# The low part of the gate and up weights on GpSimd: eight operations of 352 columns in four LSTM steps, in place of two of 1,408 columns in two steps

### What does this kernel compute?

```python
def step(carry, x_t):                      # 16 steps, one after the other
    x = x_t
    for l, (w_ih, w_hh, bias) in enumerate(layer_params):      # two layers
        h, c = carry[l]
        gates = x @ w_ih.T + h @ w_hh.T + bias
        i_g, f_g, g_g, o_g = jnp.split(gates, 4, axis=-1)
        c = jnp.exp(f_g) * c + jnp.exp(i_g) * jnp.tanh(g_g)
        h = jax.nn.sigmoid(o_g) * jnp.tanh(c)
        x = h
...
gate = fp4_linear(x, w_gate)               # both operands quantized in blocks of 16
y = fp4_linear(x, w_up)
h = jax.nn.silu(gate) * y
return fp4_linear(h, w_down)
```

### What does the change do?

`weights_low` makes a quarter of one half's difference at a time, and has two calls in each of the steps 11, 12, 13 and 14. In an odd step the first call is ahead of `rows_scaled` and the second between `rows_scaled` and `skip`. In an even step both are behind the two inverse roots and ahead of `low_xq`. TensorE waits for all eight.

```diff
+LOW = 4
...
-            def weights_low(cc):
-                pool.wait_ge(gu_high, cc + 1)
-                pool.tensor_tensor(gu_parts[:, 1, cc], wgu_t[:, cc], gu_parts[:, 0, cc].bitcast(F32), ALU.subtract
-                                   ).then_inc(gu_low, 1)
+            def weights_low(cc, part):
+                if part == 0:
+                    pool.wait_ge(gu_high, cc + 1)
+                n = 2 * INNER // LOW
+                a_, b_ = part * n, part * n + n
+                pool.tensor_tensor(gu_parts[:, 1, cc, a_:b_], wgu_t[:, cc, a_:b_],
+                                   gu_parts[:, 0, cc, a_:b_].bitcast(F32), ALU.subtract).then_inc(gu_low, 1)
...
                 if t % 2 == 0:
                     inverse_root(t // 2 - 2, 1)
-                if t in (11, 13):
-                    weights_low((t - 11) // 2)
+                if 11 <= t < 15:
+                    weights_low((t - 11) // 2, 2 * ((t - 11) % 2))
                 if t >= 5 and t % 2:
                     rows_scaled((t - 5) // 2)
+                if 11 <= t < 15:
+                    weights_low((t - 11) // 2, 2 * ((t - 11) % 2) + 1)
                 if t % 2:
                     skip((t - 3) // 2)
                 if t >= 6 and t % 2 == 0:
                     low_xq(t // 2 - 3)
...
-                        e.wait_ge(gu_low, 2)
+                        e.wait_ge(gu_low, 2 * LOW)
```

### Where does the old version spend its time?

One profiled execution on the slowest core, in us unless ns is written; L12 is line 12 of the kernel. 1 busy time (PEld: TensorE's weight loads), 2 busy tenths in 40 slices (PEclk: granted clock), 3 DMA queues, 4 the chain that ended last, 5 costly groups with the idle time before them and its releaser, 6 DMA issues.

```text
span 487.9 us, 5630 instructions
## 1 busy us (share of the span) xinstructions
PE 452.7 (93%) x1946; PEld 293.6 (60%) x1946; DVE 375.2 (77%) x692; ACT 184.3 (38%) x382; POOL 200.1 (41%) x196
## 2 busy tenths in 40 slices
PE   4889999999978999899899999999998999699997
PEld 3778888888864445678677323333323333488874
DVE  2569999969898888575389866888888876767882
ACT  1122433232722130343401245565565465444332
POOL 1354556637522331178552224343344412156541
PEclk9999999999999999789799999999999999799999
DMA  8999999744059000001000000000000000000000
GB/s 314 423 421 422 419 425 370 289 173 169 0 221 441 33 1 2 0 0 44 0 1 1 0 2 0 2 0 1 1 1 1 0 0 2 0 1 11 22 23 32
DMA packets 8139, 52.08 MB, mean 107 GB/s; under 512 B 936, under 2 KB 1968, under 8 KB 2992
## 3 DMA queue, kind: packets, MB, share of 16 engines
q1 hardware_dynamic: 8112, 51.74, 26.4%
HBM read 50.69 MB, written 1.05 MB: 106 GB/s over the span
## 4 chain that ended last, share of the span: by engine, by line
PE 41%; DVE 17%; ACT 5%; POOL 4%; issue 2%; DVEq 0%; POOLq 0%; ACTq 0%
PE ps L1491 11%; PE ps L1587 8%; PE ps L1690 7%; PE ps L1778 6%; PE ps L1811 4%; DVE pooled L1229 2%; DVE pooled L1227 2%; ACT pooled L742 2%; DVE cst L1231 1%; DVE hrow L1239 1%; DVE bst L983 1%; DVE attw L1222 1%; POOL rs L398 1%; POOL h L452 1%; DVE arena L1217 1%
## 5 line engine op out<-in xcount | busy, mean ns | idle before, releaser
L1527 PE MATMUL ps<-arena 128*128 128x256 f32 x512 | 114.1, 385 | 9.1 <-DMA arena<-in_x 9.1
L1527 PEld LDWEIGHTS ps<-arena 128*128 128x128 f32 x512 | 98.4, 193 | 23.9 <-DMA arena<-in_x 10.3
L406 POOL TENSOR_TENSOR arena<-arena,pooled 128x2048 f32<-128x2048 f32 x16 | 58.9, 3683 | 64.5 <-DVE pooled L1050 64.5
L1690 PE MATMUL ps<-arena,h0T 128*64 128x512 f32 x248 | 59.3, 601 | 3.5 <-ACT h0T L747 3.5
L648 ACT ACTIVATE arena<-arena 128x2048 f32<-128x2048 f32 x16 | 30.6, 1912 | 84.4 <-POOL arena L406 84.4
L1045 DVE TENSOR_REDUCE pooled<-arena 128x128 f32<-128x2048 f32 x16 | 36.5, 2281 | 19.1 <-DMA arena<-in_xg 19.1
L1491 PE MATMUL ps<-xtp,arena 128*128 128x512 f32 x96 | 41.8, 593 | 0.8 <-ACT xtp L626 0.8
L1587 PE MATMUL ps<-high,x_high_low 128*128 128x512 f32 x128 | 41.1, 434 | 0.0
L1048 DVE TENSOR_REDUCE pooled<-arena 128x128 f32<-128x2048 f32 x16 | 36.5, 2278 | 4.1 <-PE ps L1491 4.1
L1057 DVE TENSOR_REDUCE pooled<-arena 128x128 f32<-128x2048 f32 x16 | 36.4, 2281 | 1.4 <-ACT arena L648 1.4
L397 POOL TENSOR_SCALAR rs<-mv 128x1 f32<-128x1 f32 (+2 forms) x25 | 6.7, 266 | 70.8 <-DVE mv L987 70.8
(11 more groups left out here) (170 smaller groups left out, 753.6 us busy)
## 6 DMA issues: line engine op xcount, KB each, us to landing
arena<-in_xg SPq DMA_DIRECT2D x16, 1024.0 KB, 15.6
arena<-in_x SPq DMA_DIRECT2D x15, 1024.0 KB, 13.7
arena<-in_lstm_w SPq DMA_DIRECT2D x1, 4096.0 KB, 22.8
arena<-in_convw SPq DMA_DIRECT2D x3, 1024.0 KB, 16.9
arena<-in_experts SPq DMA_DIRECT2D x1, 2048.0 KB, 9.3
arena<-in_w_gu SPq DMA_DIRECT2D x1, 1408.0 KB, 11.6
params<-in_params SPq DMA_DIRECT2D x1, 1038.0 KB, 26.0
arena<-in_convw SPq DMA_DIRECT2D x2, 512.0 KB, 6.1
```

What stands on the lines that cost most here:

```text
L406: pool.tensor_tensor(xg[n % XG], xg[n % XG], bc(mean[:, c % 2, cc * CR + r0:cc * CR + r0 + P].unsqueeze(2), [P, P, BS]), ALU.subtract).the ...
L1527: ins = e.matmul(ps[:, 2 * (c % 2) + o, 0:CR], convw[:, k, cc, o * P:(o + 1) * P], xin[:, k // 4, k % 4, cc], start=(k == 0 and cc == 0), ...
L1690: ins = e.matmul(ps[u * SEQ:(u + 1) * SEQ, bank], src[:, cc], lstm_w[:, w, cc, u], start=(start and cc == 0), stop=(stop and cc == DC - 1))
```

### What were the times without the change?

| what | value |
|---|---|
| median time of 3 runs | 491.0 us |
| time of the profiled execution | 490.02 us |
| its span in the profile | 487.9 us |
| mean granted TensorE clock | 0.976 of full speed |
| TensorE busy | 452.7 us, 93% of the span |
| VectorE busy | 375.2 us, 77% |
| GpSimd busy | 200.1 us, 41% |
| the two L487 operations (low part), start and duration | 369.16 us, 3.18 us; 385.45 us, 3.30 us |
| L775 (high part, ScalarE), two of them | 1.38 us each, 363.5 and 382.9 us |
| GpSimd's L398, L493 ahead of the second L487 | 384.23 us for 0.56, 384.76 us for 0.73 |
| `skip` (L479) and `rows_scaled` (L483) in the chain of waits from 340 to 420 us | 3.5% and 3.1% |
| GpSimd operations of 128 x 304 (L468) between 355 and 400 us | 0.70 us each |

### What was expected?

The prediction took the LSTM loop to bound steps 11 to 15, by TensorE's matmuls or VectorE's chain through GpSimd. Its terms, 1.5 + 0.5 - 0.1 = 1.9 us, gave 489.1 us of 491.0, range 487.6 to 490.8.

### Did it help?

The edit hardly moved the run time (-0.42%).

The kernel after takes 0.9958 of the time before, 95% interval 0.9941 to 0.9974: 488.79 us median against 490.22 us (22 runs each). The medians differ by 1.43 us, the means by 1.97 us (490.29 and 488.32 us), and the ratio says some 2.1 us (0.0042 of 490.22 us). The profiled executions took 490.02 and 488.23 us, their spans are 487.9 and 486.2 us.

The account below looks back on a forecast made before the run.

Parts of the forecast that it names:

- Step 11 gives 1.5 us: Step 11: VectorE regains about 2.4 us of stall, 0.8 us go back through the later skip; counted as 1.5 us.
- The end of step 12 and step 13 give 0.5 us: End of step 12 and step 13: much of the stall stays, another piece precedes step 13's skip; counted as 0.5 us.
- A piece is 0.81 us: GpSimd's subtraction cut in four: each piece, bounding a VectorE stall, estimated at 0.81 us (3.18 to 3.30 us over four).
- In step 15 two new pieces cost nothing or 0.1 us: Step 15: two new pieces fall on a cell covered by TensorE's matmuls; nothing, or 0.1 us lost.
- The way to the other side: LSTM loop: total stall stays near 6 us, two later skips add 1.6 us, 492.6 us; slower by over 0.2%: chance 0.07.
- my account: Steps 11 to 15: VectorE makes no progress while GpSimd runs a 1,408-column subtraction, 2.7 and 3.0 us of stall.

### Why was the prediction right, and which of its terms were not?

**Main cause.** While GpSimd runs a subtraction of the gate and up weights, VectorE's cell operations on values in SBUF that start behind it are held to its end. Before, one such operation of 0.28 us took 2.98 us in step 11 and another 3.27 us in step 13. With the subtractions cut into pieces of 352 columns and spread, the one in step 11 takes 0.73 us. The stretch from TensorE's turn (transpose) of layer 0's state in step 11 to the first gate and up product fell from 44.16 to 42.63 us, 1.53 us. The kernels between show what it is made of. With the four pieces of a half together, one behind another, the stretch took 43.41 us: cutting gave 0.75 us. With the pieces spread over the four steps and none ahead of a skip it took 40.95 us: spreading gave 2.46 us more. The change has a piece ahead of the skip in steps 11 and 13, and that took 1.68 us back. With GpSimd subtracting only 16 columns of each half, and TensorE reading the high part in the place of the low part (so that kernel leaves the low part out of the product), the stretch took 40.33 us: the two subtractions had cost 3.83 us. The Trainium skill (SBUF — State Buffer, Who interferes with whom) says that a VectorE instruction with two SBUF inputs contends with a GpSimd instruction that reads SBUF, and that the later one is blocked for the whole of the other. For the subtractions the traces agree: each two-input cell operation that started behind one was held to its end, and one that started 0.02 us ahead of a subtraction kept its 0.28 us. Beside GpSimd's power operation on one value in each partition (0.57 us) they do not: two-input cell operations that started 0.08 us behind such an operation kept their 0.29 us, and here the measurement decides. Of one-input operations, the batch statistics, 0.43 us beside a running piece, were not held, and a tensor-scalar operation was (0.95 us for 0.22 us).

**"Step 11 gives 1.5 us": right, 1.37 us measured.** The forecast took 2.4 us back from the stall (2.25 us measured, 2.98 less 0.73) and gave 0.8 us to the second piece ahead of the skip. The turn of layer 0's state in step 12 came 10.69 us behind that of step 11 before and 9.32 us after, 1.37 us less. The half that is a cost was real: VectorE's wait for the skip grew from 0.69 to 1.58 us, and with that piece behind the skip the turn in step 12 came 0.83 us earlier.

**"The end of step 12 and step 13 give 0.5 us": the mis-sized term, 0.15 us measured.** The first part was better than forecast: the turn in step 13 came 0.68 us earlier still. By the turn in step 14, 0.53 of them were lost again. The forecast named the piece ahead of step 13's skip but took nothing off for it, where it had taken 0.8 us off for the same piece in step 11. It is no smaller: with that piece behind the skip, the turn in step 14 came 0.85 us earlier. VectorE's wait for that skip had grown from 0.69 to 1.59 us, and TensorE then waited 1.05 us for the state.

**"A piece is 0.81 us": too short.** It is 0.94 to 0.98 us. I divided 3.18 to 3.30 us by four. The time is not in proportion to the columns: 16 take 0.22 us, 704 take 1.68 us, and from 352 to 704 columns 0.74 us are added, which leaves some 0.2 us (an estimate) that every operation has.

**"In step 15 two new pieces cost nothing or 0.1 us": nothing.** The stalls are there (1.02 us behind the second piece, 0.70 us behind the GpSimd operation that follows it), under TensorE's matmuls; the gain since step 11's turn was 1.52 us at step 14's turn, 1.52 us at step 15's and 1.53 us at the first product.

**The way to the other side, in which the pieces catch one VectorE operation after another and the two later skips lengthen the loop by 1.6 us, to 492.6 us: both halves exist.** The skips cost 1.68 us. With a half's four pieces together in one step, four cell operations took 0.74, 1.02, 0.91 and 0.95 us, each held by a piece, the state of step 11 came only 0.28 us earlier against GpSimd's start, and the whole kernel took 0.9985 of the time before (0.9956 to 1.0015), no difference that was measured. What kept the change from 492.6 us is that only one piece meets the cell in step 11: spreading gave more than the skips cost.

**The total.** 1.9 us were forecast, the stretch gave 1.53 us and the ratio 0.9958 (0.9941 to 0.9974) says 2.1 us, or 1.3 to 2.9 us. The medians differ by 1.43 us, and at the same granted clock the kernels differ by an estimated 1.8 us, give or take 0.5 (a straight line through 93 executions of six kernels, 0.27 us for each 0.001 of clock). The difference of the two profiled spans, 1.7 us, agrees partly by chance. The 0.95 us ahead of the stretch aren't the change's. Whether the 0.78 us lost behind it, in TensorE's clock, are its own stays open: the clock fell 50.7 us behind step 11's turn before and 50.8 us after, while TensorE's idle time began 1.5 us earlier after the change. With the two operations of 704 columns for each half, with the second piece behind the skip and with the 16 columns it fell 49.0 us behind that turn, so the fall isn't at a fixed place either.

### What carries over to other kernels?

Ask of a GpSimd operation with SBUF inputs which VectorE operations run beside it, and on which of them the loop waits: cutting it helps only if the pieces meet different stretches, since pieces back to back each catch one operation (0.28 us gained in step 11 for four pieces of 0.94 us). A piece that avoids the stall but stands ahead of a result that another engine already waits for costs nearly its whole length (0.83 and 0.85 us here for 0.94 us). With it one place later the stretch was 40.95 us, 0.62 us above that of the kernel with next to no subtraction, so all eight pieces together cost some 0.6 us there. Two larger pieces in good places did as well as eight, with a stretch of 42.50 against 42.63 us. And before two kernels this close are compared by their times, look at the granted clock of each execution: 0.003 of it weighs 0.8 us here, half of what the change gave.

### What did the runs show of the hardware?

- The clock after an idle stretch differed between two executions with the same TensorE work. TensorE idled 4 us; the granted clock fell from full (2.4 GHz) to half (1.2 GHz) about 2.2 us into it in one and 3.8 us in the other. Behind the idle time TensorE worked at half for 5.1 us in the first and for 6.7 us in the second, which cost some 0.8 us more.
- Of VectorE's work beside a running GpSimd subtraction, batch statistics kept their 0.43 us, while cell operations of 0.22 to 0.29 us ended 0.08 to 0.15 us behind the GpSimd operation. Cell operations beside GpSimd's power operation on one value in each partition, 0.57 us long, kept 0.22 to 0.29 us. That only some are held wasn't in my account, which had VectorE make no progress at all.
- The idle times in front of TensorE's rows were too small a measure of what a faster partner can give: they sum to 2.9 us in steps 11 to 14 of the kernel before, and taking the subtractions away gave 3.83 us. The idle time in the stretch did fall by 2.88 us, from 3.77 to 0.89 us; the other 0.95 us are TensorE's busy time for the same matmuls, from 40.39 to 39.44 us.
